# Projection of half the token tiles inside the attention loop, and the last five weight blocks tile by tile

## The diff under test

Two things move. First, the projection of the first eight tiles in ORD (the long ones) becomes 32 jobs, one per tile and quarter of the columns, of 16 matmuls each; they are placed as "W" entries, four matmuls at a time, in slots 152 to 256 of PLAN, into PSUM bank 7. VectorE adds the residual quarter to the bank and writes it to a staging buffer, and SyncE stores it to a DRAM tensor r1d. For this, the unit outputs have only bank 6 left; ScalarE copies that bank to SBUF (Oraw) and GpSimd scales it. SyncE's queue is now written slot by slot. The stage after the attention handles pairs: one of the eight tiles whose r1 is loaded back, and one of the eight short tiles that is still projected there. Second, of the 264 weight blocks the last five (from LAST = 259) are multiplied token tile by token tile, and ScalarE evicts each tile and takes its sum of squares, so that RMS norm, residual and layer norm follow for that tile.

```diff
+NWJ = 32
+W_SLOT = [152 + p * 105 // (4 * NWJ) for p in range(4 * NWJ)]
-               + [((i + 0.5) / len(p), e) for i, e in enumerate(p)], key=lambda z: z[0])
+               + [((i + 0.5) / len(p), e) for i, e in enumerate(p)]
+               + [((i + 0.6) / W_SLOT.count(_s), ("W", W_SLOT.index(_s) + i))
+                  for i in range(W_SLOT.count(_s))], key=lambda z: z[0])
+LAST = 259
...
@@ TensorE, attention
+                    elif kind == "W":
+                        job, part = divmod(e, 4)
+                        k, dg = divmod(job, 4)
+                        if part == 0:
+                            if dg == 0:
+                                te.wait_ge(dOr[k % 2], 16 * (k // 2 + 1))
+                            if job >= 1:
+                                te.wait_ge(vWe, job)
+                        for h in range(4 * part, 4 * part + 4):
+                            if job == 0:
+                                te.wait_ge(dWo[h], 16)
+                            ins = te.matmul(bank(7), On[k % 2][:, h, :],
+                                            wo[h][:, 512 * dg:512 * dg + 512],
+                                            start=(h == 0), stop=(h == NH - 1))
...
-                        if e == PAIR0[u] and u >= 2:
-                            te.wait_ge(vO, u - 1)
+                        if e == PAIR0[u] and u >= 1:
+                            te.wait_ge(aO, u)
...
-                            ins = te.matmul(bank(6 + u % 2),
+                            ins = te.matmul(bank(6),
...
@@ TensorE, projection stage
-            for k in range(NT):
-                te.wait_ge(dOr[k % 3], 16 * (k // 3 + 1))
+            for y in range(8):
+                k = 8 + y
+                te.wait_ge(dOr[k % 2], 16 * (k // 2 + 1))
...
+                    if y >= 1:
+                        te.wait_ge(vW, 4 * (y - 1) + 2 * half + 2)
+                        x2_transposes(2 * (y - 1) + half)
...
@@ TensorE, last five weight blocks
+            for tt in range(8):
+                for t in range(LAST, NSEQ):
+                    b = t - NSEQ + 11
+                    if tt == 0:
+                        te.wait_ge(vDec, t + 1)
+                    for n in range(4):
+                        ins = te.matmul(bank(tt), hT[:, 11 * n + b, 128 * tt:128 * tt + 128],
+                                        bf(dec[t % 5][:])[:, n, :], start=False,
+                                        stop=(b == 10 and n == 3))
+                ins.then_inc(tL, 1)
...
@@ ScalarE
+                    if kind == "A" and e + 1 == PAIR0[PAIR_UNIT[e] + 1]:
+                        u = PAIR_UNIT[e]
+                        sc.wait_ge(tAV, PAIR0[u + 1])
+                        if u >= 2:
+                            sc.wait_ge(gO, u - 1)
+                        sc.activation(Oraw[u % 2][:], bank(6), AF.Copy).then_inc(aO, 1)
...
+            for j in range(10):
+                if j < 8:
+                    sc.wait_ge(tL, j + 1)
+                    sc.activation(yres[j][:, 1536:2048], bank(j), AF.Copy,
+                                  scale=UP14).then_inc(aY, 1)
+                    y_squares(j, 3)
+                    y_rstd(j)
+                if j >= 2:
+                    normalise(1, j - 2)
...
@@ VectorE
-                    elif kind == "A" and e + 1 == PAIR0[PAIR_UNIT[e] + 1]:
-                        o_evac(PAIR_UNIT[e])
+                    elif kind == "W" and e % 4 == 3:
+                        job = e // 4
+                        v.wait_ge(tW, job + 1)
+                        v.wait_ge(dXw[job % 2], 16 * (job // 2 + 1))
+                        if job >= 2:
+                            v.wait_ge(dWs[job % 2], 16 * (job // 2))
+                        v.tensor_tensor(stg[job % 2][:], bank(7), xw[job % 2][:],
+                                        ALU.add).then_inc(vWe, 1)
...
+            for y in range(8):
+
+                x = 2 * y
+                v.wait_ge(dRl[y % 2], 16 * (y // 2 + 1))
+                for dg in range(4):
+                    ins = v.bn_stats(sb1[:, 0, dg, :], x2_row(x)[:, 512 * dg:512 * dg + 512])
+                ins.then_inc(vBn, 1)
+                x2_finish(x)
+
+                x = 2 * y + 1
...
-            y_scale(1)
+            y_scale_last(0)
             for j in range(8):
                 residual(1, j)
+                if j < 7:
+                    y_scale_last(j + 1)
                 z_stats(1, j)
                 z_scale(1, j)
...
@@ GpSimd
+            for u in range(NU):
+                k, g = divmod(u, 4)
...
+                gp.wait_ge(aO, u + 1)
+                gp.wait_ge(dRr[u % 2], 16 * (u // 2 + 1))
+                if g == 0 and k >= 2:
+                    gp.wait_ge(dOs[k % 2], 16 * (k // 2))
+                gp.tensor_tensor(Ost[k % 2][:, 4 * g:4 * g + 4, :],
+                                 Oraw[u % 2][:].rearrange("p (h q) -> p h q", h=4),
+                                 Rsb[u % 2][:].rearrange("p q h -> p h q"),
+                                 ALU.mult).then_inc(gO, 1)
...
@@ SyncE
+            for s in range(NROW + 9):
+                u = (s - 5) // 4
+                if s >= 5 and (s - 5) % 4 == 0 and u < NU:
+                    k, g = divmod(u, 4)
+                    sy.wait_ge(vRc, u + 1)
+                    sy.dma_start(out=rd[u], in_=rr[:, u % 2, :]).then_inc(dRw[u % 2], 16)
+                    sy.wait_ge(dRw[u % 2], 16 * (u // 2 + 1))
+                    if u >= 2:
+                        sy.wait_ge(gO, u - 1)
...
+                while stored < NWJ and W_SLOT[4 * stored + 3] < s:
+                    sy.wait_ge(vWe, stored + 1)
+                    sy.dma_start(out=r1d[stored // 4][:, 512 * (stored % 4):
+                                                      512 * (stored % 4) + 512],
+                                 in_=stg[stored % 2][:]).then_inc(dWs[stored % 2], 16)
+                    if stored + 2 < NWJ:
+                        load_xw(stored + 2)
+                    if stored % 4 == 3 and stored // 4 + 2 < 8:
+                        load_on(stored // 4 + 2)
+                    stored += 1
```

More of the change, by code:

```diff
@@ L233, in build_program @@
     tQK, tT, tAV = sem("tQK"), sem("tT"), sem("tAV")
-    vS, vM, vL, vRc, vEv, vO = (sem("vS"), sem("vM"), sem("vL"), sem("vRc"), sem("vEv"),
-                                sem("vO"))
+    vS, vM, vL, vRc, vEv = sem("vS"), sem("vM"), sem("vL"), sem("vRc"), sem("vEv")
     aE, aEv = sem("aE"), sem("aEv")
     dWo = [sem(f"dWo{h}") for h in range(NH)]
-    dOr = [sem(f"dOr{b}") for b in range(3)]
+    dOr = [sem(f"dOr{b}") for b in range(2)]
+    dXw = [sem("dXwA"), sem("dXwB")]
+    dWs = [sem("dWsA"), sem("dWsB")]
+    dRl = [sem("dRlA"), sem("dRlB")]
+    dX2c = sem("dX2C")
+    tW, vWe, aO, gO = sem("tW"), sem("vWe"), sem("aO"), sem("gO")
     dXr = [sem("dXrA"), sem("dXrB")]
@@ L278, in build_program, with y_count @@
     EPI = {140 + 9 * j: j for j in range(8)}
+    def y_count(p, dg, tt):
+        if p == 1 and dg == 3:
+            return 28 + tt + 1
+        return 4 * (4 * p + dg) + tt // 2 + 1
     with (
@@ L288, in sbuf2, with x2_row, xt_bank @@
             return ps[:, 1024 * (k % 2):1024 * (k % 2) + 1024]
+        def x2_row(x):
+            return r1[1] if x % 2 else (r1[0], rL1)[x // 2 % 2]
+        def xt_bank(x):
+            y, m = divmod(x, 2)
+            return 4 * (y % 2) + 2 * m if x < 14 else 4 + 2 * m
         def pt(g):
@@ L416, in _, with x2_transposes @@
                         ins.then_inc(tAV, 1)
-            def x2_transposes(k):
-                te.wait_ge(aXb, k + 1)
+            def x2_transposes(x):
+                y, m = divmod(x, 2)
+                te.wait_ge(aXb, x + 1)
                 for c in range(16):
-                    dst = bf(bank(4 * (k % 2) + 2 + c // 8))
+                    dst = bf(bank(xt_bank(x) + c // 8))
                     ins = te.transpose(dst[:, 128 * (c % 8):128 * (c % 8) + 128],
-                                       x2b[k % 2][:, 128 * c:128 * c + 128], ident[:])
+                                       x2b[m][:, 128 * c:128 * c + 128], ident[:])
                     if c % 8 == 7:
                         ins.then_inc(tXT, 1)
-            te.wait_ge(vO, NU)
-            for k in range(NT):
-                te.wait_ge(dOr[k % 3], 16 * (k // 3 + 1))
+            te.wait_ge(aO, NU)
+            te.wait_ge(vWe, NWJ)
+            for y in range(8):
+                k = 8 + y
+                te.wait_ge(dOr[k % 2], 16 * (k // 2 + 1))
                 for half in range(2):
[L432 to L435, removed]
+                    if y >= 2:
+                        te.wait_ge(vW, 4 * (y - 2) + 2 * half + 2)
+                        te.wait_ge(aXT, 4 * (y - 2) + (4 if half else 2))
                     for h in range(NH):
-                        if k == 0 and half == 0:
-                            te.wait_ge(dWo[h], 16)
                         for dg in (2 * half, 2 * half + 1):
```

(165 more changed lines are left out.)

130 lines of the change are left out of this document (59 added, 71 removed).

## The program it belongs to

```python
scores = jnp.einsum('bhqd,bhkd->bhqk', q, k) * scale      # 16 heads, width 128
mask = iq >= ik - WIN                                     # WIN = 128
attn = softmax(where(mask, scores, -inf))
out = jnp.einsum('bhqk,bhkd->bhqd', attn, v) @ Wo.T       # 2048 x 2048
x = layernorm(x + out)                                    # eps 1e-5
gate, up = split(x @ dequant(gate_up).T)                  # width 5632 each
y = (silu(gate) * up) @ dequant(down).T                   # 2048
x = layernorm(x + y / sqrt(mean(y * y) + 1e-6))
```

## Baseline

| | us |
|---|---|
| median of three runs | 3737.78 |
| lowest, highest run | 3733.49, 4318.89 |
| the profiled execution's own time | 3726.73 |
| its span on the slowest core (others from 3715.4) | 3724.9 |
| TensorE busy in it | 3414.2 (92%) |
| VectorE busy in it | 2551.8 (69%) |
| ScalarE busy in it | 1164.8 (31%) |

### One profiled run, no edit

How to read it: one execution, slowest core, us unless ns; L and a number is a source line. 1 busy time by engine, 2 the same in 40 slices (tenths; PEclk the granted TensorE clock), 3 DMA queues, 4 the chain that set the end, 5 groups by cost and what they waited for, 6 DMA issues and landing times.

```text
span 3724.9 us, 53769 instructions; the slowest of 8 cores (3715.4 to 3724.9 us)
## 1 busy us (share of the span) xinstructions
PE 3414.2 (92%) x17934; PEld 1777.4 (48%) x18280; DVE 2551.8 (69%) x5535; ACT 1164.8 (31%) x1693; POOL 20.9 (1%) x40
## 2 busy tenths in 40 slices
PE   6999988888898798699899999999999999999992
PEld 3766654455555454344444444444444444444441
DVE  1443478888898798544676667667677777766665
ACT  1111148788898687422200000000001111100002
POOL 0000000000000000000000000000000000000000
PEclk9999989999999999899999999999999999999996
DMA  9532211111111833455311111142122222211114
GB/s 168 105 69 56 48 28 19 23 24 24 25 36 28 120 52 59 102 171 188 126 40 40 38 40 37 38 105 62 60 82 97 82 97 82 73 50 36 61 29 158
DMA packets 147963, 258.56 MB, mean 69 GB/s; under 512 B 68592, under 2 KB 78960, under 8 KB 137840
## 3 DMA queue, kind: packets, MB, share of 16 engines
q1 hardware_dynamic: 139824, 217.36, 21.7%
q0 software_dynamic: 7872, 37.75, 6.5%
HBM read 229.77 MB, written 63.05 MB: 79 GB/s over the span
## 4 chain that ended last, share of the span: by engine, by line
PE 80%; issue 6%; DVE 5%; DMA 4%; ACT 4%; SPq 0%; DVEq 0%; POOL 0%; ACTq 0%; another core or an unknown queue 0%; POOLq 0%
PE ps L475 33%; PE ps L490 16%; PE ps L440 6%; PE ps L340 6%; PE ps L394 5%; PE ps L371 4%; PE ps L411 4%; PE ps L335 3%; PE ps L329 3%; DVE Sbig L696 2%; ACT PTs L541 2%; ACT Pbig L520 2%; DMA rd<-rr 2%; DMA Rsb<-rd 1%; DMA wk<-wk_in 1%
## 5 line engine op out<-in xcount | busy, mean ns | idle before, releaser
L475 PE MATMUL ps<-x2T,dec 128*128 128x512 bf16 x5518 | 1211.5, 379 | 19.0 <-DVE dec L771 10.2
L475 PEld LDWEIGHTS ps<-x2T,dec 128*128 128x128 bf16 x5632 | 551.3, 98 | 678.4 <-issue 15.6
L490 PE MATMUL ps<-dec,hT 128*128 128x512 bf16 x2760 | 608.4, 379 | 11.6 <-DVE hT L850 3.2
L696 DVE TENSOR_SCALAR_CACHE_REDUCE Sbig<-ps 128x1024 f32<-128x1024 f32 (+3 forms) x464 | 507.5, 1108 | 55.1 <-PE ps L371 30.2
L520 ACT ACTIVATE Pbig<-Sbig,mneg 128x2048 bf16<-128x2048 f32 (+7 forms) x256 | 427.5, 1670 | 111.1 <-DVE mneg L714 108.2
L371 PE MATMUL ps<-K,Qt 128*128 128x512 bf16 (+2 forms) x1239 | 377.3, 368 | 81.1 <-DVE Ssml L696 46.0
L490 PEld LDWEIGHTS ps<-dec,hT 128*128 128x128 bf16 x2816 | 274.9, 98 | 345.1 <-issue 18.3
L602 ACT ACTIVATE sil<-ps 128x512 f32<-128x512 f32 x176 | 95.7, 595 | 966.6 <-PE ps L475 959.5
L411 PE MATMUL ps<-PTs,V 128*128 128x512 bf16 (+1 forms) x1130 | 358.3, 392 | 4.4 <-issue 0.2
L759 DVE TENSOR_SCALAR dec<-X 128x512 uint16<-128x512 uint16 x792 | 183.2, 287 | 248.1 <-PE ps L490 159.4
L769 DVE TENSOR_TENSOR dec<-dec,sgn 128x2048 uint16<-128x2048 uint16 x264 | 323.5, 1225 | 29.2 <-DVE sgn L765 1.8
(11 more groups left out here) (82 smaller groups left out, 2420.0 us busy)
## 6 DMA issues: line engine op xcount, KB each, us to landing
X<-units_in SPq DMA_DIRECT2D x264, 256.0 KB, 2.6
Rsb<-rd SPq DMA_DIRECT2D x64, 256.0 KB, 6.9
xres<-xres_in SPq DMA_DIRECT2D x16, 1024.0 KB, 10.0
x2d<-r SPq DMA_DIRECT2D x16, 1024.0 KB, 5.0
xs<-x_in POOLq DMA_DIRECT2D x7, 2048.0 KB, 18.0
wq<-wq_in POOLq DMA_DIRECT2D x4, 2048.0 KB, 82.2
qd<-Qst SPq DMA_DIRECT2D x64, 128.0 KB, 1.9
Qt<-qd SPq DMA_DIRECT2D x16, 512.0 KB, 9.6
```

The source lines that it names most:

```text
L475: ins = te.matmul(bank(4 * (m % 2) + 2 * up + half), wt[:, n, 128 * b:128 * b + 128], x2T[:, 4 * n + b, 512 * half:512 * half + 512], star ...
L490: ins = te.matmul(bank(tt), hT[:, 11 * n + b, 128 * tt:128 * tt + 128], wt[:, n, :], start=(b == 0 and n == 0), stop=(b == 10 and n == 3))
L696: v.tensor_scalar(S_row(s)[:, 1024 * e:1024 * e + wid], sbuf2(n)[:, :wid], -SCALE, None, ALU.mult, ALU.min, accum_out=mm[:, s % 4, e:e + 1 ...
```

## Expected

No engine was taken as full in the short tiles' attention, TensorE as full in the projection stage; 3738 - 50 (idle time filled) - 33 (end) - 7 (long tiles) = about 3648 us, range 3595 to 3700.

## Measured

The kernel now needs 0.71% less time.

| | before | after |
|---|---|---|
| median of four runs, us | 3739.48 | 3709.76 (3709.34 to 3714.79) |
| ratio to before (95% interval) | 1 | 0.9929 (0.9909 to 0.9948) |
| span of the slowest core in the profile, us | 3724.9 | 3712.9 (others from 3688.5) |

The account below looks back on a forecast made before the run.

Parts of the forecast that it names:

- The end: Epilogue after the last matmul: about 35 us of matmuls run beside it, VectorE's eight steps stay serial; gain 33 us.
- The long tiles: Attention's long tiles: taking the output eviction, about 1 us per unit, off VectorE gives perhaps another 7 us.
- the case for slower: Whole kernel: scores pushed back +112 us, single-bank waits +64, DMA-bound half stage saves only 96; 3785 us, slower 0.05.
- The move: Projection moved into the short tiles' attention: fills idle TensorE time, 105 us less 30 and 25 lost; gain 50 us.
- the slack between 1310 us and the first feed-forward matmul: TensorE idle time there: estimated 105 us, above the roughly 60 us shown, because the busy share counts overlapping matmuls.
- The standstill of 10 us: TensorE before the projection starts: said to stand still for 10 us and more, a sign that no engine is full.
- The size of that loss: Remaining projection stage and hand-over: DMA traffic per projected tile nearly doubles, DMA share 0.60 to about full; 25 us lost.

## Afterwards

### Why the forecast was wrong

The change was forecast to bring 90 us (3648 us): 50 from filling idle time of TensorE with the moved projection, 33 at the end, 7 in the long tiles. It brought 26 (3709.76 us, ratio 0.9929), no more than the end of the kernel brings alone: with the last five weight blocks taken tile by tile and the projection left where it was, the kernel took 0.9913 of the time before. The main cause of the shortfall is the single output bank that the move forced on the whole attention: it cost 35 us in the long tiles, which contain no projection. With two banks there and nothing else changed they took 684.8 us instead of 720.4, and the kernel 0.9819 of the time before, so that 41 of the missing 64 us came back, 35 of them in these tiles. The rest is the moved projection itself, forecast at 50 us. In the changed kernel it lengthened the short tiles by 77 us and took 82 us off the later stage (core 0; 8 us returned on the average of the cores); with two banks in the long tiles it returned about 26 us. The short tiles are here the part of the attention from slot 160 of 256 to the last exponential.

**The end: right.** Forecast was that VectorE's eight serial steps, each a little longer, overlap some 35 us of matmuls, for 33 us. Measured: from the last matmul to the end 31.8 us instead of 66.4 (34.6 gained), a step of 6.4 us instead of 5.96.

**The long tiles: wrong in sign.** Forecast was a gain of 7 us, because the eviction of the unit's output leaves VectorE; measured was a loss of 21 (699.1 to 720.4). The gain itself was there and even larger: with two banks the long tiles take 14 us less than before the change (699.1 to 684.8). The step that failed was to leave the wait for the single bank to the case for slower, at 1 us per unit, and to put it at nothing in the sum. The waits of TensorE in the long tiles of the changed kernel show it (us in total, times, longest):

```profile
PE ps L463 <- ACT Oraw L598: 34.4, 22, 2.3
```

22 times in 32 units the first product waits for the copy of the previous unit's output, up to 2.3 us, because ScalarE works in its own order and has an exponential of 1.9 us and an eviction of 0.6 us ahead of the copy. In the trace of the changed kernel the granted clock of core 0 fell to its lower level (1.2 of 2.4 GHz) nine times in the long tiles, for 3.4 us each, and each time within 1 us of the end of such a wait, of 1.4 to 2.3 us. Before the change and with two banks it did not fall there at all, once it had risen in the first 25 us of the long tiles. Nine stretches at half speed cost about 15 us at most, by estimate (9 times half of 3.4); TensorE's busy time for the same matmuls rose by 12 us (604.8 to 616.9), and its idle time by 9. The Trainium skill says on the page "TensorE: Matmul & The Clock Gate" (section "A second HAM failure mode: psum-queue depth-cycling") that in a kernel which cycles through PSUM banks the engine idles in short pieces between groups of matmuls, often enough for the clock to oscillate between its two levels. Here one bank is used again and again, but in the short idling and the falling clock the trace agrees: the longest of these waits is 2.3 us, and the clock falls nine times.

**The move: the size of the idle time was wrong.** The forecast put the slack between 1310 us and the first feed-forward matmul at 105 us, of which 30 would be lost in the attention and 25 in the stage. It had raised the 105 from about 60 us of shown idle time, because the busy share counts overlapping matmuls. This step failed. TensorE's idle time between these points is 70 us before the change, and the overlap hid little: with the loads and stores of the moved work taken out, the short tiles took 267.6 us against 211.0 before the change, 57 us more for about 103 us of moved matmuls, so by estimate some 46 us could be filled there at best, and 40.5 us of idle time show. The standstill of 10 us, named beside the 65% of 1500 to 1600 us, lies within that window. And not all of the 70 us could be reached: some 28 us lay between the last exponential and the feed-forward part, behind the attention. Of the 40.5 us in the short tiles 16 were filled. A sum that takes idle time only from the stretch into which the work goes would have had about 40 us to give, and less after the loss in the stage. The size of that loss was near: the stage lost 22 us, as TensorE's idle time in it rose from 28 to 50 us.

**Why even the 40 us were not filled.** With the jobs' loads and stores taken out and all their matmuls kept, the short tiles took 267.6 us on every core, TensorE 97% busy: close to the matmuls' own limit. The changed kernel took 279 to 290 us, so their traffic cost 12 to 22 us more, mostly in the last 32 slots, where a unit is about 7 us of work. With three quarters of the matmuls taken out and the traffic kept, the stretch took 232 to 273 us, with VectorE waiting for the residual quarter and the granted clock at 0.91 to 0.96 of full; with both taken out 222 to 225 on four cores. So both limits count, and neither alone is "the" cause in the short tiles. The cost of the traffic is not fixed either: with two banks in the long tiles and all of the traffic, four cores took 267.9 us, as if it were free, and four 280 to 288. It went with the time that a residual quarter took to land, 4.9 to 5.3 us on the first four and 6.5 to 7.4 on the others; what makes that differ is open.

**The stage.** It works on two tiles per step with 80% TensorE and 90% DMA from 1750 to 1800 us, and starts late: SyncE's queue issues the loads of the stage only behind the last units' reciprocals, so TensorE waits 15 us for the first On tile, as before, and VectorE 30 us for the first row that comes back from r1d. Three later waits for On tiles, 19 us together, are new. An earlier issue of these loads was not tried, so how much of the 22 us belongs to that order and how much to the DMA engines, which the forecast had made responsible, is open.

### What to carry to other kernels

Work that is moved beside another loop is worth only the idle time inside that loop, and not the idle time on either side of it; count it from windows cut exactly at the loop's ends. Look first at what the move takes from the code that it does not touch: here one PSUM bank, taken for work in the second half of the attention, cost 35 us in the first half, where the bank stood unused. Keep two buffers wherever the engine that empties one has long instructions ahead of it in its own order.

### What the runs showed of the hardware

A small store behind larger transfers of the same queue landed only after them. The store is the 2 KB of a unit's reciprocals, for which SyncE waits before it loads them back. In the short tiles its median from issue to landing was 2.2 to 3.8 us on the eight cores before the change and 3.8 to 5.8 us after it; the two rows below are of core 0, before and after, in that stretch.

```profile
rd<-rr SPq DMA_DIRECT2D x24, 2.0 KB, 2.5
```

```profile
rd<-rr SPq DMA_DIRECT2D x24, 2.0 KB, 5.8
```

After the change 144 of 192 such stores were issued while an earlier transfer of SyncE was still under way, and none of them landed before it. The Trainium skill says on the page "DMA: Bandwidth & Descriptors" (section "Queues, rings and completion order") that the DMAs which SyncE issues share one row of rings, whose descriptors are consumed in ring order. The trace agrees with that: the store issued at 1647.3 us, right behind a store of 512 KB, one of 256 KB and the load of a residual quarter, landed at 1657.2 us, 0.2 us after the last of them, and only then did SyncE issue the load that waits for it.
